# Writing out the expert stage's loop over groups of four tiles, on all engines

## The edit

The programs of GpSimd, ScalarE, VectorE and TensorE no longer loop over tiles 3 to 58. Every tile's step is written out, with its number and its semaphore counts as constants. On TensorE the tiles are still written in groups of four, and each group still begins with a load of the expert number of the tile before it; the tile's own expert number, its weight slot and the wait for that expert's weights come from registers as before. SyncE's program is as it was.

```diff
@@ gpsimd, scalar and vector alike @@
             for t in range(3):
                 step(t, t % 4)
-            with pool.Fori(0, 14) as j:
-                for k in range(4):
-                    step(j * 4 + (3 + k), (3 + k) % 4)
-            for t in range(59, NT + 1):
+            for t in range(3, NT + 1):
                 step(t, t % 4)
@@ tensor @@
             for t in range(3):
                 step(t, t, 0, 0, 0, 0)
             pe.wait_ge(s_tab, 1)
-            with pe.Fori(0, 14) as j:
-                steps(expert_of(j * 4 + 2), [(j * 4 + (3 + k), (3 + k) % 4) for k in range(4)])
-            steps(expert_of(58), [(t, t % 4) for t in range(59, NT + 1)])
+            for t in range(3, NT + 1, 4):
+                steps(expert_of(t - 1), [(n, n % 4) for n in range(t, min(t + 4, NT + 1))])
```

## The program it belongs to

```python
x = x + jnp.tanh(g_xattn[0]) * _L0_xattn_ref(ctx_1024, _layernorm(x, axis=-1), mask_BxS2_bk0, ...)
x = x + jnp.tanh(g_ffn[0]) * _L0_ffn_ref(_layernorm(x, axis=-1), ...)

# in _L0_ffn_ref
bids = jax.nn.sigmoid(jnp.einsum('bsh,eh->bse', x, conf_w) + conf_b) * wealth
top_bids, selected_experts = jax.lax.top_k(bids, 2)
routing_weights = jax.nn.softmax(top_bids, axis=-1)
combine = jnp.sum(jax.nn.one_hot(selected_experts, E) * routing_weights[..., None], axis=2)
def ffn(gw, uw, dw):
    g = jnp.einsum('bsh,ih->bsi', x, gw)
    u = jnp.einsum('bsh,ih->bsi', x, uw)
    return jnp.einsum('bsi,hi->bsh', jax.nn.silu(g) * u, dw)
output = jnp.einsum('ebsh,bse->bsh', jax.vmap(ffn)(gate_w, up_w, down_w), combine)
```

## Baseline

| | |
|---|---|
| Time, median of three | 1578.9 us (1577.46 to 1582.53) |
| Profiled execution, its time | 1587.32 us |
| Profiled execution, its span | 1585.8 us |
| Granted TensorE clock, mean of the span | 0.97 |
| PE busy, from 997 to 1204 us | 205.78 of 207.00 us |
| PE busy, from 1312 to 1503 us | 189.78 of 191.00 us |
| PE busy, from 1503 to 1548 us | 22.98 of 45.00 us |
| DMA share there | 0.86 |
| Instruction fetches | 125 packets, 1.63 MB |

### Its profile

The page is one execution under the profiler, slowest core; times in us unless marked ns, Lnnn a source line. Parts: engine busy times, 40 slices in busy tenths (PEclk is TensorE's granted clock), DMA queues, the critical chain, the costliest instruction groups (busy, mean ns, idle before and its releaser), DMA issues.

```text
span 1585.8 us, 36772 instructions
## 1 busy us (share of the span) xinstructions
PE 1423.7 (90%) x11912; PEld 1084.1 (68%) x11913; DVE 951.0 (60%) x2367; ACT 839.9 (53%) x1859; POOL 601.5 (38%) x665
## 2 busy tenths in 40 slices
PE   1999999999999999999998379999999999999946
PEld 1566666666666665666665367888888888888845
DVE  4688888988889889898888432333332323333311
ACT  4678777778777787777775122232232223223211
POOL 5345445546456465464542312222222222222211
PEclk9999999999999999999999579999999999999978
DMA  4143333424333434242433668111115851111192
GB/s 133 38 137 124 119 135 121 159 90 147 117 133 131 154 108 158 92 164 91 156 108 143 189 206 258 29 27 27 30 27 147 241 165 27 27 30 27 29 274 70
DMA packets 70989, 181.66 MB, mean 115 GB/s; under 512 B 11664, under 2 KB 33552, under 8 KB 70864
## 3 DMA queue, kind: packets, MB, share of 16 engines
q1 hardware_dynamic: 54464, 153.66, 29.1%
q0 software_dynamic: 15264, 24.25, 7.6%
q10 hardware_dynamic: 1136, 2.12, 0.4%
HBM read 106.91 MB, written 73.09 MB: 114 GB/s over the span
## 4 chain that ended last, share of the span: by engine, by line
PE 67%; DVE 12%; DMA 9%; ACT 6%; issue 4%; SPq 1%; ACTq 0%; POOL 0%; POOLq 0%; DVEq 0%
PE fP L1245 16%; PE yP L1245 10%; PE gP L1245 10%; PE uP L1245 9%; DMA W<-split_experts 5%; PE simP L1293 4%; PE ptP L1303 4%; PE oP L1245 4%; PE aP L1429 3%; PE tP L1245 3%; ACT pr L679 2%; DVE ms L890 2%; DMA out<-ysb,xt 2%; DVE pT L896 1%; ACT pT L686 1%
## 5 line engine op out<-in xcount | busy, mean ns | idle before, releaser
L1183 DVE TENSOR_TENSOR act_h<-uP,sg 128x512 f32<-128x512 f32 x126 | 87.1, 691 | 290.5 <-ACT sg L788 273.0
L1245 PE MATMUL gP<-W,xT 128*128 (+1 forms) x756 | 211.1, 415 | 32.6 <-issue 26.8
L1245 PE MATMUL fP<-zTs,ws 128*128 128x112 f16 (+1 forms) x1536 | 220.9, 294 | 12.9 <-POOL zTs L464 9.0
L788 ACT ACTIVATE sg<-gP 128x512 f32<-128x512 f32 x126 | 75.4, 599 | 289.8 <-PE uP L1245 289.8
L579 POOL DMA_INDIRECT out<-ysb,xt x63 | 100.5, 1595 | 272.1 <-ACT ysb L800 257.3
L1245 PEld LDWEIGHTS yP<-W,aT 128*128 128x128 f32 x1512 | 191.3, 193 | 10.3 <-issue 5.4
L1245 PE MATMUL yP<-W,aT 128*128 (+1 forms) x1512 | 193.0, 284 | 4.8 <-DVE aT L1187 4.8
L1245 PE MATMUL uP<-W,xT 128*128 (+1 forms) x756 | 197.2, 397 | 0.0
L1245 PE MATMUL fP<-ws,zTs 128*128 128x512 f16 x768 | 186.9, 379 | 7.1 <-DVE kT L880 6.9
L890 DVE CUSTOM_DVE_ANT_0 ms<-simP,madd,sim_undo 112x488 f32<-112x488 f32 x256 | 183.8, 718 | 3.3 <-PE simP L1293 2.0
L1187 DVE TENSOR_TENSOR aT<-aP,aT 128x512 fp32r<-128x512 f32 x126 | 86.4, 686 | 164.9 <-ACT aT L794 164.9
(11 more groups left out here) (194 smaller groups left out, 2311.5 us busy)
## 6 DMA issues: line engine op xcount, KB each, us to landing
split_experts<-wparts SPq DMA_DIRECT2D x32, 1536.0 KB, 6.6
W<-split_experts SPq DMA_DIRECT2D x64, 768.0 KB, 6.0
wr<-wffn SPq DMA_DIRECT2D x32, 768.0 KB, 7.9
xc<-ctxt SPq DMA_DIRECT2D x32, 375.0 KB
xt<-routed_rows POOLq DMA_DIRECT2D x63, 129.0 KB, 2.4
xl<-x SPq DMA_DIRECT2D x32, 112.0 KB
xres<-x SPq DMA_DIRECT2D x32, 112.0 KB, 8.2
out<-x SPq DMA_DIRECT2D x32, 112.0 KB, 1.9
```

The costliest lines, as they stand in the source:

```text
L788: nc.scalar.activation(sg[i][:, :], gP[i][:, :], ACT.Silu).then_inc(s_silu, 1)
L1183: nc.vector.tensor_tensor(act_h[i][:, :], uP[i][:, :], sg[i][:, :], ALU.mult).then_inc(s_act, 1)
L1245: last = nc.tensor.matmul(o, lhs(k, a), rhs(k, c), start=n == 0, stop=n == len(todo) - 1)
```

## On the chip

The edit hardly moved the run time (-0.34%).

The written-out kernel takes 1578.13 us (1575.27 to 1581.26, 20 runs). Run beside it, the kernel before took 1584.09 us (1577.46 to 1588.96, 20 runs). The first three of these runs, from which the prediction started, had a median of 1578.9 us. The ratio is 0.9966 with a 95% interval of 0.9956 to 0.9976, so the change is worth 5.4 us (0.0034 x 1584.09), between 3.8 and 7.0 us.

A forecast was written before the change was run, and what follows sets the result against it. The prediction took TensorE to bound the expert stage, with weight loads also holding it from 1204 and 1503 us. Twelve turns at 0.48 us (5.8 us) less 0.5 us gave 1578.9 - 5.3 = 1573.6 us, range 1569 to 1579 us.

The forecast's parts named there:

- TensorE bounds the stage: Expert stage: TensorE's matmuls leave almost no gap between weight loads; other engines' waits have slack; earlier gains carry through loads.
- A turn costs 0.48 us: Start of each TensorE loop turn: gate product starts 0.84 us after the transposes, against 0.36 us inside a turn.
- Twelve of the 14 turns count: TensorE's loop: turns near 952.8 and 1270.0 us lose their gain waiting for transfers; the rest give 12 x 0.48 = 5.8 us.
- The load of the previous expert's number: Head of each group of tiles on TensorE: this load stays and may keep 0.5 us of the gap in all.
- the sum of 5.3 us: Whole kernel: predicted gain subtracted from 1578.9 us, being 5.8 us for twelve turns less 0.5 us kept by the load.
- The fetches of the longer code: Expert stage: about 52 more tiles of instructions, fetched over DMA engines shared with weight loads; little cost expected.
- The rival: Weight loads or group heads: late fetches stall TensorE some 10 us, giving 1584 us; slower by over 0.3% had 0.10.
- The time of 1573.6 us: Whole kernel: forecast time, 1578.9 - 5.3 us; faster by over 0.3% had 0.54, within 0.3% 0.36.

## Afterwards

### Why the prediction was right, and where one of its steps was not

The main cause of the measured 5.4 us is a delay of TensorE at the first tile of each turn of its loop. There the gate product started 0.85 us after the transposes before it (mean of the 11 turns in the quiet stretches); in the changed kernel it starts after 0.36 us. 11 x 0.49 = 5.4 us. With TensorE's program alone written out the ratio to the kernel before was 0.9963 (0.9948 to 0.9978), with all the others' written out and TensorE's left as it was 0.9998 (0.9985 to 1.0011).

Point by point:

- *TensorE bounds the stage, the other engines have slack, and what is won before a load of weights carries through.* This is right. The two runs above show the first two parts, and the third fits them, since the gain of the whole kernel is as large as the delays that went away in the quiet stretches.
- *A turn costs 0.48 us and nothing is to be won inside one.* This is right: 0.49 us in the mean, and the pitch of a tile inside a group was 9.47 us before and after. With turns of eight tiles the delay stood only at every eighth tile, with 0.84 us from transposes to gate product, so it is a price for each turn.
- *Twelve of the 14 turns count; two fall into the wait for a transfer.* Eleven are seen to count. At the other three the delay went away as well, but they lie in stretches with loads of weights. The twelfth, near 1229 us, lies in one that took between 81.60 and 87.38 us in eleven traces, and half a microsecond can't be found in it. The measured gain, 3.8 to 7.0 us, doesn't decide it either: it would allow 14 turns, 6.9 us. So whether three turns give nothing isn't shown.
- *The load of the previous expert's number, which stays at the head of each group of four tiles, keeps 0.5 us in all.* This is the step that missed. It keeps nothing: the changed kernel's heads have 0.35 or 0.36 us like every other tile. That the sum of 5.3 us came so near to 5.4 us is in part luck: this miss of 0.5 us and the 0.5 us of a twelfth turn, if it gave nothing, cancelled.
- *The fetches of the longer code cost little.* This is right: they rose from 1.63 to 2.26 MB, and PE was busy for 207.00 of 207.00 us and 178.00 of 178.00 us in the quiet stretches. A kernel with its loops kept and one register load moved off the head of each turn lost the same delays at 1.63 MB. It had a ratio of 0.9964 (0.9948 to 0.9980), against 0.9966 for the written-out one, so the longer code costs nothing that these intervals show. The rival, in which fetches stall TensorE by some 10 us, did not come about.
- *The time of 1573.6 us.* It started from a median of 1578.9 us of three runs. Over 20 runs the kernel before had a median of 1584.09 us, and the changed one 1578.13 us. The ratio was as forecast (0.9966), and it was the starting point that lay low, by 5.2 us, which is as much as the whole effect. The 1578.13 us fall into the range of 1569 to 1579 us by 0.9 us; had the forecast started from 1584.09 us it would have been 1578.8 us.

The same wrong step hides what a turn is made of. The prediction took the loop for the cost and that load for a remnant. The runs and their traces show a head of serial work with a limit up to which it is free. The work is that of TensorE's sequencer, which carries out branches, register operations and loads of registers itself (PEldq in the profile) while the array still computes the products that it was given before. In the kernel before, at the turn whose transposes start at 1110.70 us and whose gate product starts at 1111.54 us, two expert numbers are loaded (count: shortest, median and longest ns, start of the first and the last in us):

```profile
L1441 PEldq TENSOR_LOAD <-t_exp_i x2: 299/300/300, 1109.6 to 1110.3; - x2
L1441 PEldq SEQ_ASSERT  x2: 18/18/18, 1110.1 to 1110.9; - x2
```

In the changed kernel, where the transposes start at 1110.05 us and the gate product at 1110.41 us:

```profile
L1432 PEldq TENSOR_LOAD <-t_exp_i x2: 296/297/298, 1108.4 to 1109.0; - x2
L1432 PEldq SEQ_ASSERT  x2: 18/18/18, 1109.0 to 1109.6; - x2
```

In both kernels the sequencer begins the head 1.65 us before the array begins the transposes, and the gate product's weights can be loaded 0.33 us after that at the earliest (means of the 11 heads). So 1.98 us of work at the head are free. The head of the loop takes 2.50 us, from the step of the loop's count to the load of the gate product's weights, and 0.52 us of it show; the gate product itself starts 0.49 us late. The head of the written-out code takes 1.76 us, from its first register load to the point where it is ready for the gate product's weights, and 0.22 us are left over (this point is put 0.15 us behind the last register operation, the distance that the loop shows). The loop's 0.74 us more are 0.52 us for the step of the count, the jump back and the register operation behind it, and 0.22 us for register work where the written-out code has constants. Less the 0.22 us that are left over this gives 0.52 us. So the loop's own work costs something only because the rest of the head, with its two loads, has already used 1.76 of the 1.98 us that are free.

The other runs fit this sum. Branches that don't jump back took 0.34 us at the head of the written-out code, which is 0.12 us over what is left there, and 0.13 us showed. The tile number in a register made the head 0.22 us longer, no more than is left over, but the sequencer reached it 0.08 us later, and 0.07 us showed. A third load lengthened the loop's head by 0.76 us, and the distance grew in full, from 0.85 to 1.61 us. In the written-out code, with a constant address, it takes 0.65 us, and the distance grew by 0.43 us, from 0.36 to 0.79 us. With one load taken off the loop's head, the head takes 1.74 us and nothing showed: the distance was 0.36 us at every turn and the ratio 0.9964 (0.9948 to 0.9980), the same as for writing all out.

What holds the sequencer's lead at 1.65 us when it comes to the head isn't shown by any run. Of the 0.65 us of a load 0.36 us are the load and the rest are the register operation and the bounds check behind it; whether the check can be left out wasn't tried. Nor was whether GpSimd's or ScalarE's loops would cost something in a kernel that they bound.

### What to carry to other kernels

Before a loop is written out, look at the distance between the last instruction of a turn and the first of the next on the engine that bounds the stage, and add up the sequencer's own instructions between them, register loads above all. Here one load of 0.76 us stood at the head and wasn't needed until four products later; moved there, it gave the whole gain, a ratio of 0.9964, with the loop kept and 0.63 MB less of instructions fetched. Work of TensorE's sequencer was free here up to 1.98 us and then cost its full price, so parts tried one at a time can each look cheap, and one part taken away can give everything back.

### What the runs showed of the hardware that was not expected

- Loading one number from SBUF into a register of TensorE's sequencer, with its bounds check, took 0.76 us of serial time in the loop and 0.65 us with a constant address, of which the load's own record is 0.30 us. Two such loads in a row ahead of the gate product delayed nothing in written-out code.
- The sequencer began this work 1.65 us before the array reached the transposes, so that 1.98 us of it were hidden, and everything above showed.
- A compare and branch of TensorE's sequencer that jumps back took 215 to 238 ns, and one that isn't taken 74 to 83 ns. The Trainium skill's page "Advanced Engine Details and Errata", section "Control Flow Timing", gives about 108 ns for a compare and branch; here the measured times differ from it in both cases. With the register operations beside it, the jump back took 0.52 us and the branch not taken 0.34 us.
- A jump back over a body of eight tiles cost no more than one over four (0.84 and 0.85 us from transposes to gate product), and neither had its body fetched again: TensorE's instruction queue carried 1.26 and 1.21 MB, against 1.75 MB with the tiles written out.
